# Row sums scaled by the quantisation step before their reciprocal, and one factor instead of two in the GpSimd normalisation

## The chip, the cores and the metric

The kernel runs on one core of one Trainium2 chip. The metric is the device time of one execution in microseconds (us). A run's time is given as the median of several executions; one further execution was profiled, and all rows below come from it.

## What is computed

The reference is one transformer block for each of 128 sequences of 128 tokens with 256 features: self-attention, cross-attention to a context, and a gated feed-forward part, each behind a layer norm. Both attentions have 16 heads of 16 features. Queries, keys, values and the softmax itself are quantised to 8 bits. For this change only the attention matters:

```python
def _fq(x, delta, zp, n_bits):
    xi = _round_ste(x / delta) + zp
    xq = jnp.clip(xi, 0.0, 2.0 ** n_bits - 1.0)
    return (xq - zp) * delta
...
sim = jnp.einsum('bhid,bhjd->bhij', _fq(q, dq, 128.0, 8), _fq(k, dk, 128.0, 8)) * SCALE
attn = jax.nn.softmax(sim, axis=-1)
out = jnp.einsum('bhij,bhjd->bhid', _fq(attn, dw, 0.0, 8), _fq(v, dv, 128.0, 8))
```

The kernel keeps the quantised softmax as whole numbers, round(exp / (sum * dw)), and puts the step `dw` back later in the output projection's weights.

## The kernel before

**Work units.** The 128 sequences are taken in 32 groups of 4. For each sequence and each attention the 16 heads are done in two halves of 8 heads; such a half is called a duo here. There are 512 duos (128 sequences, 2 attentions, 2 halves), numbered in order; sixteen of them belong to one turn of the main loop, which has 16 steps `t`. A duo of index n uses buffer `r = n % 2` of each of the tiles `ex`, `total`, `inv_total`, `pn` and `pt`, so duo n + 2 writes where duo n was.

**A duo's way through the engines.** TensorE writes scores to `S` (PSUM). VectorE takes the negated row maxima (`negmax`, a reduction of 128x1024) and multiplies them to `shift` (128x8). ScalarE makes the exponentials `ex` of 8 heads, 128x128 each, and for some heads the row sums too (table `ACT_SUMS`); VectorE sums the other heads (`row_sum`, writes `total`), then `sum_inverse` writes the reciprocals `inv_total` (128x8). GpSimd (`normalise`) writes the whole numbers into the low bytes of `pn`, 8 instructions of 128x128, float in and uint8 out, each with two per-partition factors: `inv_total` of the head and `inv_delta`, the reciprocal of the step. SyncE then issues one transposing DMA from `pn` to `pt`, and TensorE multiplies `pt` with the values into `O`. Rings of two tie this together: ScalarE may start `ex` of duo n + 2 only when GpSimd has normalised duo n (`norm_done`), and VectorE may overwrite `inv_total` under the same condition.

**Other work.** TensorE, ScalarE and VectorE also do the projections and the feed-forward part as jobs. The table `JOBS` puts them, by hand, into the 16 steps; their results pass through three PSUM banks `L`. GpSimd also does the small layer-norm arithmetic (`ln_rstd`: `neg_mean`, `var_eps`, `rstd`, `offset`) and three additions of a bias row per turn (`with_bias`: `xr`, `xb2`, `xb3`, 128x1024 each).

**What sets the order.** Each engine has its own instruction queue, written in step order by its `body`; semaphores join them. In VectorE's `body`, step t takes for the duo of step t - 1 first `row_sum`, then jobs that `late` names, then `sum_inverse`; behind them come `row_max` and `max_shift` of a coming duo and the casts and jobs. Nothing on an engine passes what stands ahead of it in its queue.

Of the kernel before, what the change touches and what calls it, by code (L numbers as in the profile page):

```python
# [26 lines left out]
F32, F32R, BF16, F16 = mybir.dt.float32, mybir.dt.float32r, mybir.dt.bfloat16, mybir.dt.float16  # L27
I8, U8, U16, I32 = mybir.dt.int8, mybir.dt.uint8, mybir.dt.uint16, mybir.dt.int32
ALU = mybir.AluOpType
# [3 lines left out]
P = 128  # L33
# [121 lines left out]
def build(nc, a, out):  # L155
    ctx = ExitStack()
    with ctx:
        def sb(name, shape, dt):
            return ctx.enter_context(nc.sbuf_tensor(name, shape, dt))

        def sem(name):
            return ctx.enter_context(nc.semaphore(name))
# [12 lines left out]
        delta = sb("delta", [P, 8], F32)  # L175
        inv_delta = sb("inv_delta", [P, 8], F32)
# [38 lines left out]
        negmax = sb("negmax", [P, 2, 8], F32)  # L215
        shift = sb("shift", [P, 2, 8], F32)
        total = sb("total", [P, 2, 8], F32)
        inv_total = sb("inv_total", [P, 2, 8], F32)
        pn = sb("pn", [P, 2, 1024], U16)
        pt = sb("pt", [P, 2, 8, P], F16)  # L220
# [10 lines left out]
        emptied = [sem(f"emptied{b}") for b in range(NL)]  # L231
        scores_done = sem("scores_done"); pv_done = sem("pv_done")
        max_done = sem("max_done"); shift_done = sem("shift_done"); exp_done = sem("exp_done")
        total_done = sem("total_done"); inv_done = sem("inv_done"); norm_done = sem("norm_done")
        pt_in = [sem(f"pt_in{r}") for r in range(2)]; o_done = sem("o_done")
        hi_done = {k: sem(f"{k}_hi") for k in ("ctxT", "ln1T", "ln2T", "ln3T")}
        bn_done = [sem(f"bn_done{s}") for s in (1, 2, 3)]
# [22 lines left out]
        def wait(eng, s, value):  # L260

            if not isinstance(value, int) or value > 0:
                eng.wait_ge(s, value)

        def run(eng, body):

            for i in range(-1, FIRST_FULL):
                body(Iteration(i, i))
            with eng.Fori(FIRST_FULL, NG - 1) as i:
                body(Iteration(i, LOOP))  # L270
            for i in range(NG - 1, NG + 3):
                body(Iteration(i, i))
# [22 lines left out]
        def wait_all_before(eng, it):  # L295

            for b in range(NL):
                wait(eng, emptied[b], used_before(it, b))

        def wait_x2(eng, it):  # L300

            wait_emptied(eng, it, "wo2", 3)
            if it.bank("wo2", 2) != it.bank("wo2", 3):
                wait_emptied(eng, it, "wo2", 2)

        def unit(it, t):

            if it.like == 0:
                return t // 2
            if it.like == NG:  # L310
                return (STEPS * (NG - 1) + t) // 2
            return it.i * (STEPS // 2) + (t - STEPS // 2) // 2
# [354 lines left out]
        def _(dve):  # L667
# [89 lines left out]
            def total_count(it, t):  # L757

                made = [k for k in range(STEPS) if ACT_SUMS[k] < 2]
                done = len([k for k in made if k <= t])  # L760
                half = len([k for k in made if k < STEPS // 2])
                if it.like == 0:
                    return done
                return it.i * len(made) - (len(made) - half) + done - (half if it.like == NG else 0)
# [8 lines left out]
            def sum_inverse(it, t):  # L773
                n, r = it.duo(t), t % 2
                if ACT_SUMS[t] < 2:
                    dve.wait_ge(total_done, total_count(it, t))

                wait(dve, norm_done, n - 1)
                dve.reciprocal(inv_total[:, r, :], total[:, r, :]).then_inc(inv_done, 1)  # L779

            def cast(it, kind, arg):

# [120 lines left out]
            def body(it):  # L903
                for t in range(STEPS):
                    b1, t1 = it.back(t - 1)
                    if b1.has_duo(t1):
                        row_sum(b1, t1)
                    for j in b1.step_jobs(t1):
                        if late(b1, t1, *j):
                            job(b1, *j)  # L910
                    if b1.has_duo(t1):
                        sum_inverse(b1, t1)

                    f, ft = it.ahead(t + 1)
                    if f.has_duo(ft):
                        row_max(f, ft)
                    jobs = [j for j in it.step_jobs(t) if not late(it, t, *j)]
                    turns = 2 if jobs and jobs[0][0].endswith("T") else 0
                    if t % 2 and jobs and jobs[0][0] == "wo1":
                        turns = 1  # L920
                    for j in jobs[:turns]:
                        job(it, *j)
                    if f.has_duo(ft):
                        max_shift(f, ft)
                    for kind, arg in b1.step_jobs(t1):
                        if kind in ("q1", "k1", "q2", "k2"):
                            cast(b1, kind, arg)
                    for j in jobs[turns:]:
                        job(it, *j)
                    layer_norms(it, t)  # L930
# [4 lines left out]
        @block.gpsimd  # L935
        def _(pool):
            pool.memset(ident_f[:, :], 0.0).then_inc(const_pool, 1)
            pool.wait_ge(const_pool, 1)
            pool.affine_select(out=ident_f[:, :], in_=ident_f[:, :], compare_op=ALU.not_equal, fill=1.0, base=0,
                               pattern=[[-1, P]], channel_multiplier=1).then_inc(const_pool, 1)  # L940
            pool.wait_ge(par_done, 1)

            def normalise(it, t):

                n, r, att = it.duo(t), t % 2, t // 8
                pool.wait_ge(inv_done, n + 1)

                wait(pool, pt_in[r], unit(it, t) * 16)
                pool.sem_inc(pool_waited, 1)
                low = pn[:, r, :].bitcast(U8).rearrange("p (h k b) -> p h k b", k=P, b=2)  # L950
                for h in range(8):
                    last = pool.tensor_scalar(low[:, h, :, 0], ex[:, r, h * P:(h + 1) * P],  # L952
                                              inv_total[:, r, h:h + 1], inv_delta[:, 4 * att + 3:4 * att + 4],
                                              ALU.mult, ALU.mult)
                last.then_inc(norm_done, 1)

            def ln_rstd(it, st, g):

                pool.wait_ge(mv_done[st], g + 1)

                wait(pool, norm_x[st], g)
                pool.sem_inc(pool_waited, 1)
                pool.tensor_scalar(neg_mean[:, st, :], mv[:, st, :, 0], -1.0, None, ALU.mult)
                pool.tensor_scalar(var_eps[:, st, :], mv[:, st, :, 1], EPS, None, ALU.add).then_inc(eps_done[st], 1)
                pool.wait_ge(eps_done[st], 2 * g + 1)
                pool.tensor_tensor(rstd[:, st, :], var_eps[:, st, :], minus_half[:, :], ALU.pow).then_inc(eps_done[st], 1)  # L966
                pool.wait_ge(eps_done[st], 2 * g + 2)
                pool.tensor_tensor(offset[:, st, :], neg_mean[:, st, :], rstd[:, st, :], ALU.mult).then_inc(rstd_done[st], 1)

            def with_bias(dst, src, n):  # L970
                return pool.tensor_tensor(dst[:, :, :], src[:, :, :], bias_row[:, n, :].unsqueeze(1).to_broadcast([P, GS, D]),
                                          ALU.add)

            def body(it):
                i = it.i
                for t in range(STEPS):
                    b1, t1 = it.back(t - 1)
                    if b1.has_duo(t1):
                        normalise(b1, t1)
                    if t == 1 and it.has(-1):  # L980
                        ln_rstd(it, 1, i - 1)
                    if t == 4 and it.has(-2):
                        ln_rstd(it, 2, i - 2)
                    if t == 4 and it.has(-1):

                        wait_all_before(pool, it)
                        if it.has(-2):
                            wait_x2(pool, it)
                        with_bias(xb2, xa, 1).then_inc(xb2_done, 1)
                    if t == 5 and it.has(1):  # L990
                        ln_rstd(it, 0, i + 1)
                    if t == 12 and it.has(-2):

                        wait_x2(pool, it)
                        pool.wait_ge(out_done, (i - 2) * 32 + 16)
                        with_bias(xb3, x2, 2).then_inc(xb3_done, 1)
                    if t == 15 and it.has(1):
                        pool.wait_ge(xr_in, (i + 2) * 16)
                        with_bias(xr, xr, 0).then_inc(xb1_done, 1)

            run(pool, body)
# [22 lines left out]
```

## Time and profile before

| what | value |
|---|---|
| median of the runs | 3125.11 us (3123.76 to 3129.17, 3 runs) |
| the profiled execution's own time | 3117.04 us |
| its span, first to last instruction | 3115.2 us |
| mean granted TensorE clock | 0.957 of full speed |

The profiled execution was 8 us, 0.26%, below the median. Its span leaves 1.8 us outside the instructions. A duration read from it is therefore set against 3117.04 us, and the difference that comes out is then taken from the median.

### The profile page before, as it was taken

The page shows a single profiled execution, that of the slowest core. Times are in us where ns is not written, and L with a number is a line of the kernel's source. Part 1 is how long each engine was busy: PE and PEld are TensorE (multiplying, and loading weights), DVE is VectorE, ACT ScalarE, POOL GpSimd, SP SyncE. Part 2 cuts the span into 40 slices and gives each one's busy share as a digit, 9 for nine tenths or more (in the row PEclk, how much of TensorE's full clock was granted, in tenths as well). Part 3 has the DMA queues.
Part 4 walks back from the last instruction along what each step waited for, and adds up shares of the span by engine and source line. Part 5 has one row for each costly group of instructions (what it writes and reads, how often), then busy time and mean ns, then how long its engine had stood idle before and what let it go on. Part 6 is the DMA issues. An engine that isn't in the chain of part 4 may idle for free.

```text
span 3115.2 us, 65505 instructions
## 1 busy us (share of the span) xinstructions
PE 2649.0 (85%) x16476; PEld 1973.3 (63%) x16476; DVE 2129.8 (68%) x4384; ACT 2327.2 (75%) x7930; POOL 2238.5 (72%) x4582
## 2 busy tenths in 40 slices
PE   2567888888888898888898888888888888988888
PEld 2345666666666666666666666666666666666666
DVE  3477777767777767777766777776777777667762
ACT  0467777878777778787787877787888777787772
POOL 0478787778777777877777877877787777777752
PEclk9778999999999999999999999999999999999999
DMA  2233333333333333333333333333333333333321
GB/s 86 48 69 68 66 68 68 68 68 75 68 65 68 75 64 72 72 65 67 72 68 68 75 68 66 69 78 67 66 77 66 68 68 72 62 77 66 70 42 28
DMA packets 617875, 209.88 MB, mean 67 GB/s; under 512 B 548304, under 2 KB 617296, under 8 KB 617296
## 3 DMA queue, kind: packets, MB, share of 16 engines
q1 hardware_dynamic: 617552, 207.06, 31.4%
q14 instruction: 301, 2.47, 0.3%
q8 instruction: 22, 0.36, 0.0%
HBM read 55.99 MB, written 16.78 MB: 23 GB/s over the span
## 4 chain that ended last, share of the span: by engine, by line
PE 32%; ACT 29%; POOL 14%; issue 12%; DVE 7%; DMA 4%; DVEq 0%; SPq 0%; POOLq 0%; ACTq 0%
ACT ex L597 16%; PE L L452 14%; POOL pn L952 12%; PE L L473 10%; ACT L597 5%; DMA pt<-pn 3%; PE S L533 3%; ACT gelu L625 2%; PE L L444 2%; PE O L549 2%; POOL rstd L966 1%; ACT h L632 1%; ACT xin L632 1%; DVE bn L875 1%; DVE negmax L747 1%
## 5 line engine op out<-in xcount | busy, mean ns | idle before, releaser
L952 POOL TENSOR_SCALAR pn<-ex,inv_total,inv_delta 128x128 uint8<-128x128 f32 x4096 | 1849.4, 470 | 677.3 <-DVE inv_total L779 665.7
L597 ACT ACTIVATE ex<-S,shift 128x128 f32<-128x128 f32 x4096 | 1286.4, 391 | 324.3 <-POOL pn L952 312.5
L747 DVE TENSOR_REDUCE negmax<-S 128x8 f32<-128x1024 f32 x512 | 617.5, 1206 | 135.1 <-PE S L533 126.3
L597 ACT ACTIVATION_READ_ACCUMULATOR ex<-S,shift 128x1 f32 x2176 | 510.1, 234 | 0.0
L473 PE MATMUL L<-w,y 128*128 128x256 f32 x2048 | 499.2, 400 | 3.4 <-DVE xb L849 1.7
L473 PEld LDWEIGHTS L<-w,y 128*128 128x128 f32 x2048 | 407.2, 203 | 64.5 <-DVE xb L849 3.1
L452 PE MATMUL L<-hf_hi,w_hi 128*128 128x512 f32 x1024 | 436.4, 426 | 2.0 <-DVE y L844 1.7
L452 PE MATMUL L<-hf_lo,w_hi 128*128 128x512 f32 x1024 | 404.7, 395 | 0.0
L452 PE MATMUL L<-hf_hi,w_lo 128*128 128x512 f32 x1024 | 404.6, 395 | 0.0
L533 PE MATMUL S<-km,qb 32*128 32x256 bf16 x2048 | 206.1, 278 | 222.2 <-ACT ex L597 217.3
L771 DVE TENSOR_REDUCE total<-ex 128x4 f32<-128x512 f32 (+1 forms) x352 | 307.1, 872 | 97.8 <-ACT ex L597 97.8
L549 PE MATMUL O<-pt,vp 128*32 128x128 f16 x4096 | 215.4, 226 | 119.7 <-DMA pt<-pn 115.0
L622 ACT ACTIVATE q<-L,qk_bias 128x512 int8<-128x512 f32 x192 | 133.7, 696 | 230.0 <-PE L L452 229.8
L549 PEld LDWEIGHTS O<-pt,vp 128*32 128x32 bf16 x4096 | 124.0, 97 | 286.1 <-DMA pt<-pn 144.8
L473 PE MATMUL L<-wo,o 128*128 128x256 f32 x1024 | 294.4, 413 | 0.6 <-ACT o L604 0.6
L533 PEld LDWEIGHTS S<-km,qb 32*128 32x128 bf16 x2048 | 59.5, 92 | 344.7 <-ACT ex L597 228.6
L844 DVE SCALAR_TENSOR_TENSOR y<-L,ff_bias,gelu 128x512 f32<-128x512 f32 x256 | 191.3, 748 | 89.0 <-PE L L452 78.5
L452 PEld LDWEIGHTS L<-hf_hi,w_hi 128*128 128x128 f32 x1024 | 192.6, 188 | 68.8 <-issue 26.4
L452 PEld LDWEIGHTS L<-hf_hi,w_lo 128*128 128x128 f32 x1024 | 192.2, 188 | 47.1
L452 PEld LDWEIGHTS L<-hf_lo,w_hi 128*128 128x128 f32 x1024 | 193.0, 188 | 38.8
L473 PEld LDWEIGHTS L<-wo,o 128*128 128x128 f32 x1024 | 194.5, 205 | 35.1 <-issue 1.9
L804 DVE TENSOR_TENSOR hq_lo<-L,hq_hi 128x512 fp32r<-128x512 f32 x192 | 124.3, 685 | 87.9 <-ACT hq_hi L612 87.9
(98 smaller groups left out, 4427.1 us busy)
## 6 DMA issues: line engine op xcount, KB each, us to landing
xin<-in_x SPq DMA_DIRECT2D x32, 512.0 KB, 3.7
xr<-in_x SPq DMA_DIRECT2D x32, 512.0 KB, 3.8
xin<-in_ctx SPq DMA_DIRECT2D x32, 512.0 KB, 3.8
out<-xb SPq DMA_DIRECT2D x64, 256.0 KB, 2.2
pt<-pn SPq DMA_TRANSPOSE x512, 3.1
ex<-in_ff_w SPq DMA_DIRECT2D x2, 1024.0 KB
w<-in_ff_w SPq DMA_DIRECT2D x1, 1024.0 KB, 7.5
ex<-in_a_wq SPq DMA_DIRECT2D x2, 256.0 KB
```

The costliest lines, as they stand in the source:

```text
L444: last = pe.transpose(L[it.bank(kind, c)][:, s * P:(s + 1) * P], src[:, s, c * P:(c + 1) * P], ident_f[:, :])
L452: last = pe.matmul(dst, w(x, c), h(y, c), start=n == 0, stop=n == 3 * blocks - 1)
L473: last = pe.matmul(dst, h(c), w(c), start=c == 0, stop=c == blocks - 1)
L533: last = pe.matmul(S[:, p, c * 256:(c + 1) * 256].rearrange("p (h k) -> p h k", h=2), qb[att][rows, c, s * P:(s + 1) * P], km[att][rows, c ...
L549: last = pe.matmul(O[32 * p:32 * p + 32, c * P:(c + 1) * P], vp[att][:, s, par, 4 * c + p, :], pt[:, r, 4 * q + 2 * c + par, :], start=par ...
L597: last = act.activation(ex[:, r, h * P:(h + 1) * P], S[:, 2 * r + q, (h % 4) * P:(h % 4 + 1) * P], ACT.Exp, bias=shift[:, r, h:h + 1], sca ...
L622: act.activation(q8[:, st, k % 2, :], L[bank][:, :], ACT.Identity, bias=bias).then_inc(emptied[bank], 1)
L747: dve.tensor_reduce(negmax[:, r, :], heads(S[:, 2 * r:2 * r + 2, :].rearrange("p a n -> p (a n)")), AX.X, ALU.max, negate=True).then_inc(m ...
L771: dve.tensor_reduce(total[:, r, 0:m], heads(ex[:, r, 0:m * P]), AX.X, ALU.add).then_inc(total_done, 1)
L804: dve.tensor_tensor(lo[:, arg, :], L[bank][:, :], hi[:, arg, :].bitcast(F32), ALU.subtract).then_inc(emptied[bank], 1)
L844: dve.scalar_tensor_tensor(out=y[:, arg, :], in0=L[bank][:, :], scalar=ff_bias[:, arg:arg + 1], in1=gelu[:, arg % 4, :], op0=ALU.add, op1= ...
L952: last = pool.tensor_scalar(low[:, h, :, 0], ex[:, r, h * P:(h + 1) * P], inv_total[:, r, h:h + 1], inv_delta[:, 4 * att + 3:4 * att + 4], ...
```

## The change

VectorE multiplies the 8 row sums of a duo by the quantisation step `delta` into a new tile `level` (128x8) and takes the reciprocal of that. A semaphore `level_done` stands between the two, since the second reads what the first writes. The 8 GpSimd instructions of the duo then multiply by `inv_total` alone. The new instruction does not wait for `norm_done`; the reciprocal still does.

```diff
+        level = sb("level", [P, 2, 8], F32)
         inv_total = sb("inv_total", [P, 2, 8], F32)
...
-        total_done = sem("total_done"); inv_done = sem("inv_done"); norm_done = sem("norm_done")
+        total_done = sem("total_done"); level_done = sem("level_done"); inv_done = sem("inv_done"); norm_done = sem("norm_done")
...
                 n, r = it.duo(t), t % 2
                 if ACT_SUMS[t] < 2:
                     dve.wait_ge(total_done, total_count(it, t))
+                dve.tensor_scalar(level[:, r, :], total[:, r, :], delta[:, 4 * (t // 8) + 3:4 * (t // 8) + 4], None,
+                                  ALU.mult).then_inc(level_done, 1)
 
                 wait(dve, norm_done, n - 1)
-                dve.reciprocal(inv_total[:, r, :], total[:, r, :]).then_inc(inv_done, 1)
+                dve.wait_ge(level_done, n + 1)
+                dve.reciprocal(inv_total[:, r, :], level[:, r, :]).then_inc(inv_done, 1)
...
                 for h in range(8):
                     last = pool.tensor_scalar(low[:, h, :, 0], ex[:, r, h * P:(h + 1) * P],
-                                              inv_total[:, r, h:h + 1], inv_delta[:, 4 * att + 3:4 * att + 4],
-                                              ALU.mult, ALU.mult)
+                                              inv_total[:, r, h:h + 1], None, ALU.mult)
                 last.then_inc(norm_done, 1)
```

On VectorE, in the main loop at steps 4 and 5, where the queue goes from the last down-projection job (`xb`) through a reciprocal, the next duo's maximum and shift to the next row sum, the kernel before has:

```order
L849 TENSOR_TENSOR xb<-L,xb 128x256
L776 ISA
L779 RECIPROCAL inv_total<-total 128x8
L744 REGISTER_ALU
L747 TENSOR_REDUCE negmax<-S 128x8
L754 TENSOR_SCALAR shift<-negmax,score_scale 128x8
L768 REGISTER_ALU
L771 TENSOR_REDUCE total<-ex 128x4
```

And the changed kernel has there:

```order
L853 TENSOR_TENSOR xb<-L,xb 128x256
L777 ISA
L778 TENSOR_SCALAR level<-total,delta 128x8
L783 RECIPROCAL inv_total<-level 128x8
L745 REGISTER_ALU
L748 TENSOR_REDUCE negmax<-S 128x8
L755 TENSOR_SCALAR shift<-negmax,score_scale 128x8
L769 REGISTER_ALU
L772 TENSOR_REDUCE total<-ex 128x4
```

One instruction is new, ahead of the reciprocal, and everything behind it stands as it stood. The same holds at each of the 512 reciprocals.

On GpSimd, in the main loop where one duo is normalised, then a layer norm's small arithmetic runs and three more duos follow, the kernel before has:

```order
L952 TENSOR_SCALAR pn<-ex,inv_total,inv_delta 128x128 x8
L963 TENSOR_SCALAR neg_mean<-mv 128x4
L964 TENSOR_SCALAR var_eps<-mv 128x4
L965 ISA
L966 TENSOR_TENSOR rstd<-var_eps,minus_half 128x4
L967 REGISTER_ALU
L968 TENSOR_TENSOR offset<-neg_mean,rstd 128x4
```

And the changed kernel:

```order
L956 TENSOR_SCALAR pn<-ex,inv_total 128x128 x8
L966 TENSOR_SCALAR neg_mean<-mv 128x4
L967 TENSOR_SCALAR var_eps<-mv 128x4
L968 ISA
L969 TENSOR_TENSOR rstd<-var_eps,minus_half 128x4
L970 REGISTER_ALU
L971 TENSOR_TENSOR offset<-neg_mean,rstd 128x4
```

The count and order are the same; each of the 4096 `pn` instructions has lost one operand and one operation.

## Rows read from the trace of the kernel before

**Rows 1.** The page: busy time by engine, the last chain by engine and line.

```profile
PE 2649.0 (85%) x16476; PEld 1973.3 (63%) x16476; DVE 2129.8 (68%) x4384; ACT 2327.2 (75%) x7930; POOL 2238.5 (72%) x4582
...
PE 32%; ACT 29%; POOL 14%; issue 12%; DVE 7%; DMA 4%; DVEq 0%; SPq 0%; POOLq 0%; ACTq 0%
ACT ex L597 16%; PE L L452 14%; POOL pn L952 12%; PE L L473 10%; ACT L597 5%; DMA pt<-pn 3%; PE S L533 3%; ACT gelu L625 2%; PE L L444 2%; PE O L549 2%; POOL rstd L966 1%; ACT h L632 1%; ACT xin L632 1%; DVE bn L875 1%; DVE negmax L747 1%
```

**Rows 2.** Waits of all engines: us in total, times, longest us.

```profile
POOL pn L952 <- DVE inv_total L779: 665.7, 287, 23.7
ACT ex L597 <- POOL pn L952: 312.5, 181, 6.6
...
PE O L549 <- DMA pt<-pn: 115.0, 55, 4.2
```

**Rows 3.** The last chain, 1435 to 1456 us: start us, us, what.

```profile
1441.34 0.20 DVE inv_total L779
...
1442.69 2.60 POOL pn L952 x6
...
1445.99 1.14 POOL rstd L966
...
1447.89 1.44 POOL pn L952 x3
...
1451.63 3.04 DMA pt<-pn
...
1454.71 0.41 PE O L549 x8
```

**Rows 4.** The last chain, 1400 to 1600 us, one turn later.

```profile
1533.69 0.20 DVE inv_total L779
```

**Rows 5.** The last chain, 1570 to 1600 us.

```profile
1577.96 0.21 DVE inv_total L779
...
1578.88 2.38 POOL pn L952 x6
...
1582.25 1.28 ACT L597
```

**Rows 6.** Timeline of PE, 1450 to 1456 us: start us, us, instructions, idle before.

```profile
1454.71 0.41 PE L549 MATMUL O<-pt,vp 128*32 128x128 f16 x8 [3.03 <-DMA pt<-pn]
```

**Rows 7.** POOL's groups by form: busy us, mean ns of one, idle before.

```profile
L963 POOL TENSOR_SCALAR neg_mean<-mv 128x4 f32<-128x4 f32 x96 | 22.4, 233 | 107.6 <-DVE mv L880 99.9
...
L939 POOL TENSOR_SCALAR_AFFINE_SELECT ident_f<-ident_f 128x128 f32<-128x128 f32 x1 | 0.3, 292 | 0.2 <-POOL ident_f L937 0.2
L937 POOL MEMSET ident_f<- 128x128 f32 x1 | 0.2, 204 | 0.3 <-POOLq L1014 0.3
...
L1014 POOL MEMSET const-float32-1.0<- 128x1 f32 x1 | 0.1, 98 | 0.0
```

**Rows 8.** Tiles pn and shift: ns of one (min/median/max), first and last start.

```profile
L952 POOL TENSOR_SCALAR pn<-ex,inv_total,inv_delta x4096: 439/450/960, 109.3 to 3052.3; 128x128 uint8<-128x128 f32 x196
...
L754 DVE TENSOR_SCALAR shift<-negmax,score_scale x512: 219/256/1973, 105.7 to 3039.8; 128x8 f32<-128x8 f32 x171
```

**Rows 9.** Timeline, 1737 to 1741 us, two instructions that overlap.

```profile
1737.64 2.40 POOL L971 TENSOR_TENSOR xb<-xa,bias_row 128x1024 f32<-128x1024 f32 x1 [0.21 <-issue]
...
1738.98 1.08 DVE L754 TENSOR_SCALAR shift<-negmax,score_scale 128x8 f32<-128x8 f32 x1
```

**Rows 10.** Timeline, 1460.9 to 1468.2 us, around a with_bias addition.

```profile
1461.19 2.37 POOL L971 TENSOR_TENSOR xb<-xa,bias_row 128x1024 f32<-128x1024 f32 x1 [0.21 <-issue]
...
1461.99 0.19 DVE L779 RECIPROCAL inv_total<-total 128x8 f32<-128x8 f32 x1
1462.10 1.17 DVE L747 TENSOR_REDUCE negmax<-S 128x8 f32<-128x1024 f32 x1
1463.31 0.27 DVE L754 TENSOR_SCALAR shift<-negmax,score_scale 128x8 f32<-128x8 f32 x1
...
1467.95 0.60 ACT L597 ACTIVATE ex<-S,shift 128x128 f32<-128x128 f32 x2
```

## The prediction

> **What bounds the kernel now.** I read the page first. No engine is full: TensorE 85% busy, ScalarE 75%, GpSimd 72%, VectorE 68%, and the chain that ended last is spread in the same way, 32% on PE, 29% on ACT, 14% on POOL, 12% of it on the `pn` line alone [rows 1]. So the kernel is bound by hand-overs between engines, and busy shares say little. What counts is where GpSimd's normalisation is the piece that everyone waits for.
>
> The waits show both sides of it. GpSimd stood idle 287 times, 665.7 us in all, until a reciprocal came: at these places it starts the moment VectorE lets it. ScalarE stood idle 181 times, 312.5 us, until GpSimd had freed `ex`, and TensorE 55 times, 115.0 us, until `pt` had landed [rows 2]. An edit of the reciprocal and an edit of `pn` therefore both lie on paths that are waited for.
>
> The chain in order of time shows the place that comes back in every turn of the loop. From 1441.34 us it runs through one reciprocal, then through GpSimd without a break (8 `pn`, the layer norm's small arithmetic with `rstd`, 8 `pn` again, shown here in their longest pieces), then through the transposing DMA, 3.04 us, to the `O` matmuls at 1454.71 [rows 3]. TensorE was idle 3.03 us ahead of these matmuls [rows 6], so whatever GpSimd gains or loses there, up to 3 us, TensorE gains or loses too. The same reciprocal stands on the chain again at 1533.69 [rows 4], 92.35 us later. There are 512 / 16 = 32 turns; the first and last are only partly like this one, and I count 30. A second place, a reciprocal and 8 `pn` that release ScalarE, is on the chain at 1577.96 [rows 5], but no such piece stands in the turn of rows 3; elsewhere on the chain there may be more.
>
> **What the change costs and gives.** Three terms.
>
> *GpSimd, one factor less.* A `pn` instruction takes 450 ns in the median [rows 8]. No row shows the new form (one operation, one pointer operand, uint8 out), so I bound it. Below: nothing is saved, 0 ns. A loss by dropping an operand and an operation I leave out of the sum, but the upper end of the range has room for some. Above: the only 128x128 instruction on GpSimd that reads one tensor and has no pointer is the affine select, 292 ns [rows 7]; the saving can hardly pass 450 - 292 = 158 ns. In between: a one-operation tensor_scalar without pointers on 128x4 takes 233 ns, so 450 - 233 = 217 ns pay for 124 more elements, for two pointers and for the second operation. The memsets say what elements alone cost, 204 ns for 128 and 98 ns for one, 106 ns [rows 7]. That leaves 111 ns for two operations with their two pointers, above what the small instruction holds already. I give half of it to the operation and the pointer that go: **55 ns** saved for each instruction, 0.44 us for each duo.
>
> *VectorE, one instruction more.* `level` has the kind and shape of `shift` (128x8, floats in SBUF, one pointer factor), whose shortest is 219 ns [rows 8]; with the hand-over that `shift` shows behind `negmax` (1462.10 + 1.17 to 1463.31, 0.04 us [rows 10]) it puts **0.26 us** ahead of the reciprocal. In all 512 x 0.26 = 133 us on VectorE, 68% to 73%. Nothing hides it where GpSimd waits for the reciprocal. Where GpSimd is still busy with the duo before, it is hidden.
>
> *The port.* `shift` at 1738.98 began while GpSimd's addition of 1737.64 ran, and took 1.08 us instead of some 0.22; it ended at 1740.06, just behind the addition's end at 1740.04 [rows 9]. The longest `shift` is 1973 ns [rows 8]. So an instruction of this kind waits until the running GpSimd instruction is over, and `level` will too. The SBUF page of the Trainium skill ("SBUF — State Buffer", section "Who interferes with whom") has this as an exclusive lock on a port pair that GpSimd shares with VectorE's two-port modes, which tensor_scalar can enter; the trace agrees, with the 1.08 us above. Behind a `pn` the wait is below 0.45 us and GpSimd is busy then anyway. Behind a `with_bias` addition it is longer. At 1461.99 the reciprocal now runs in the shade of an addition that ends at 1463.56 [rows 10]: `level` will hold VectorE until then, 1.6 us, the reciprocal ends some 0.2 us later, and GpSimd's next `pn` starts about 0.5 us later than now. Behind it `negmax` and `shift` come 1.8 to 2.0 us later, `shift` ending near 1465.5. ScalarE takes up the next `ex` at 1467.95 [rows 10], 2.4 us after that. So this stall stays hidden; I price it at nothing, and give it a rival.
>
> *The sum.* In each turn 16 `pn` save 16 x 0.055 = 0.88 us and one reciprocal comes 0.26 us later: -0.62 us, over 30 turns **-18.6 us**. The `pn` line holds 12% of 3115.2 us on the chain, 374 us, some 830 instructions at 450 ns [rows 1, 8]. Without the 480 counted, 350 are left, at 55 ns -19 us, against 350 / 8 = 44 reciprocals at 0.26 us, +11. Of the -8 us I take half, **-4 us**, since a second path of ScalarE or TensorE is close beside these. Together -22.6 us, from the profiled 3117.0 us to 3094. That execution lies 8 us below the median, so for the median: 3125.1 - 22 = **3103 us**, 0.7% faster.
>
> The change breaks even where 16 x saving = 0.26 us, at 16 ns, if one reciprocal a turn is on the path; with two or three per 16 to 24 `pn`, near 30 ns.
>
> **A rule that speaks against it.** The `pn` rows differ from the 128x4 row by 217 ns for 124 elements, 1.75 ns each [rows 7, 8]. The page "GPSIMD Engine Reference" of the Trainium skill (section "3.1 Elementwise — side-by-side cycle accounting") says that a body with up to two operations per element is bound by its port, at 1.03 cycles per element, an estimate of 0.86 ns at its 1.2 GHz. By it the second operation is free and the sum has only its cost. The row is twice as long as that, so in this form something beyond the port costs time; whether it is the operation, the pointer or neither, no row tells.
>
> **The rivals.**
>
> *The instruction is not shorter (the other side).* Then the 0.26 us stay. For it: GpSimd's tensor_scalar may spend its time on a loop that is the same for one operation and two. Against: the 111 ns that elements and fixed part leave over. Price: one reciprocal a turn gives +8 us; three a turn (rows 3 and 5 show two places) +23 us; I take +20, **3145 us**. It decides whenever less than 16 to 30 ns are saved. Its upper end adds VectorE's 133 us as far as they lie in its own 7% of the chain (10 us) and the port waits: some 3160. The skill's rule above is this case.
>
> *The port wait reaches ScalarE.* If the `shift` behind a blocked `level` is late for its `ex`, each turn loses at that addition what lies beyond the 2.4 us of spare time; with all three additions of a turn and 0.5 us each beyond it, 30 x 1.5 = 45 us, less the 22 gained: **3148 us**. For it: `shift` rows of 1973 ns. Against: the spare time in rows 10. It needs ScalarE to come within 2 us behind `shift` in every turn.
>
> *The gain is taken up elsewhere.* GpSimd gets faster, but the `O` matmuls wait next for something that ends just ahead of them, and the balance is near zero: **3122 us**. For it: the spread of the chain. Against: 3.03 us of idle TensorE.
>
> *The saving is larger.* At 100 ns a turn gives 16 x 0.1 - 0.26 = 1.34 us, 40 us over 30 turns, with half of what is left some 10 more: **3075 us**.
>
> **How the numbers follow.** Saving of some 35 to 80 ns that reaches the end (forecast): 0.36, its own range 3092 to 3116. Larger saving: 0.10. Break-even or taken up: 0.14. Not shorter: 0.33. Port wait: 0.07. What a measurement can tell here is about 0.2%, 6 us. Faster 0.46 (the forecast and the larger saving), same 0.14, slower 0.40. The range leaves out most of the larger saving and the top of the slower cases: **3082 to 3155 us**.
>
> **What would show each step right or wrong.** The mean of `pn` near 395 ns, or still 450. A row `level` of 0.22 us at its shortest and up to 2 us where it meets an addition. GpSimd's `pn` behind a waited-for reciprocal 0.26 us later, and the stretch of rows 3, from the reciprocal to the DMA, shorter by 0.6 us. TensorE's wait for `pt` shorter, 115 us falling to about 95. If the `pn` mean stays, the prediction is wrong at its first term. If it falls and the time does not, it is wrong on where the gain goes, and a wait for another releaser will stand ahead of the `O` matmuls or of `ex`.

## The result, and the profile after

The changed kernel takes 3460.19 us (median of 4 runs, 3456.11 to 3466.33) against 3125.06 us before: **10.7% slower**, ratio 1.107 with a 95% interval of 1.105 to 1.109. The forecast was 3103 us.

The page of the changed kernel shows where to look; these lines answer to [rows 1].

```profile
span 3455.3 us, 66108 instructions
...
PE 2758.1 (80%) x16476; PEld 2046.0 (59%) x16476; DVE 2336.5 (68%) x4896; ACT 2335.8 (68%) x7930; POOL 2861.9 (83%) x4582
...
POOL 38%; ACT 19%; PE 15%; DVE 12%; issue 12%; DMA 2%; POOLq 1%; DVEq 0%; SPq 0%; ACTq 0%
POOL pn L956 34%; ACT ex L598 11%; PE L L453 7%; PE L L474 5%; ACT L598 4%; DVE level L778 3%; POOL rstd L969 2%; DVE total L772 2%; DMA pt<-pn 2%; ACT gelu L626 1%; PE L L445 1%; DVE bn L879 1%; PE S L534 1%; ACT L626 1%; DVE inv_total L783 1%
```

GpSimd, which was to be relieved, has 623 us more work (2238.5 to 2861.9) with the same 4582 instructions, and its share of the last chain went from 14% to 38%. The rows of the tiles `pn` and `level` (ns of one, min/median/max; first and last start in us) name the instruction:

```profile
L956 POOL TENSOR_SCALAR pn<-ex,inv_total x4096: 597/608/1172, 109.9 to 3391.8; 128x128 uint8<-128x128 f32 x196
...
L778 DVE TENSOR_SCALAR level<-total,delta x512: 193/231/2428, 109.2 to 3387.0; 128x8 f32<-128x8 f32 x171
```

A `pn` that multiplies by one factor takes 608 ns; with two it took 450 [rows 8]. That is 158 ns longer, where 55 ns shorter was forecast. The waits turned over (us, times, longest us); compare [rows 2]:

```profile
ACT ex L598 <- POOL pn L956: 659.6, 290, 7.2
POOL pn L956 <- DVE inv_total L783: 391.5, 212, 23.5
...
PE O L550 <- DMA pt<-pn: 265.3, 103, 5.0
```

ScalarE waits twice as long for GpSimd as before, and TensorE more than twice as long for `pt`; GpSimd waits 274 us less for its reciprocals. The last chain (the work that ended last, followed back) shows it in one piece. In the window 1590 to 1640 us it enters GpSimd ahead of 1589.43 and leaves it, into `ex`, at 1624.72: 35 us in which the end of the kernel hangs on GpSimd's queue alone (`pn`, the layer norm's small arithmetic and one addition). In [rows 3] that stretch was 10 us.

```profile
1589.43 1.78 POOL pn L956 x3
...
1597.70 5.41 POOL pn L956 x9
...
1604.07 4.11 POOL pn L956 x7
...
1612.75 4.69 POOL pn L956 x8
...
1624.72 0.58 ACT ex L598 x2
```

### The profile page after: what moved, and what is told of

Read it like the earlier page. It is cut to its first block, busy times and chain, and to the rows that moved or that the text cites. A ratio compares the mean times of both kernels' runs of the same rounds, so it can differ in the third digit from the quotient of the medians.

```text
span 3455.3 us, 66108 instructions
## 1 busy us (share of the span) xinstructions
PE 2758.1 (80%) x16476; PEld 2046.0 (59%) x16476; DVE 2336.5 (68%) x4896; ACT 2335.8 (68%) x7930; POOL 2861.9 (83%) x4582
## 4 chain that ended last, share of the span: by engine, by line
POOL 38%; ACT 19%; PE 15%; DVE 12%; issue 12%; DMA 2%; POOLq 1%; DVEq 0%; SPq 0%; ACTq 0%
POOL pn L956 34%; ACT ex L598 11%; PE L L453 7%; PE L L474 5%; ACT L598 4%; DVE level L778 3%; POOL rstd L969 2%; DVE total L772 2%; DMA pt<-pn 2%; ACT gelu L626 1%; PE L L445 1%; DVE bn L879 1%; PE S L534 1%; ACT L626 1%; DVE inv_total L783 1%
## 5 line engine op out<-in xcount | busy, mean ns | idle before, releaser
L956 POOL TENSOR_SCALAR pn<-ex,inv_total 128x128 uint8<-128x128 f32 x4096 | 2467.9, 627 | 393.8 <-DVE inv_total L783 391.5
L748 DVE TENSOR_REDUCE negmax<-S 128x8 f32<-128x1024 f32 x512 | 625.6, 1222 | 78.0 <-PE S L534 76.1
L598 ACT ACTIVATION_READ_ACCUMULATOR ex<-S,shift 128x1 f32 x2176 | 496.1, 228 | 0.0
L534 PE MATMUL S<-km,qb 32*128 32x256 bf16 x2048 | 214.2, 287 | 295.1 <-ACT ex L598 237.5
L453 PE MATMUL L<-hf_hi,w_hi 128*128 128x512 f32 x1024 | 445.3, 435 | 2.0 <-DVE y L848 1.7
L550 PE MATMUL O<-pt,vp 128*32 128x128 f16 x4096 | 225.6, 234 | 271.4 <-DMA pt<-pn 265.3
L474 PE MATMUL L<-wo,o 128*128 128x256 f32 x1024 | 308.7, 429 | 1.0 <-ACT o L605 0.6
L778 DVE TENSOR_SCALAR level<-total,delta 128x8 f32<-128x8 f32 x512 | 208.2, 407 | 20.2 <-ACT ex L598 12.2
```

The source lines that it names most:

```text
L453: last = pe.matmul(dst, w(x, c), h(y, c), start=n == 0, stop=n == 3 * blocks - 1)
L474: last = pe.matmul(dst, h(c), w(c), start=c == 0, stop=c == blocks - 1)
L534: last = pe.matmul(S[:, p, c * 256:(c + 1) * 256].rearrange("p (h k) -> p h k", h=2), qb[att][rows, c, s * P:(s + 1) * P], km[att][rows, c ...
L550: last = pe.matmul(O[32 * p:32 * p + 32, c * P:(c + 1) * P], vp[att][:, s, par, 4 * c + p, :], pt[:, r, 4 * q + 2 * c + par, :], start=par ...
L598: last = act.activation(ex[:, r, h * P:(h + 1) * P], S[:, 2 * r + q, (h % 4) * P:(h % 4 + 1) * P], ACT.Exp, bias=shift[:, r, h:h + 1], sca ...
L748: dve.tensor_reduce(negmax[:, r, :], heads(S[:, 2 * r:2 * r + 2, :].rearrange("p a n -> p (a n)")), AX.X, ALU.max, negate=True).then_inc(m ...
```

## The experiments

### A price list of GpSimd's forms

No code of the loop is changed. Behind GpSimd's last work stand, among others:

```diff
+                eight(u8, fac, two, ALU.mult, ALU.mult)
+                eight(u8, fac, 1.0, ALU.mult, ALU.mult)
+                eight(u8, 1.0, 1.0, ALU.mult, ALU.mult)
+                eight(u8, fac, None, ALU.mult)
+                eight(u8, 2.0, None, ALU.mult)
```

`eight` issues 8 instructions `tensor_scalar(out, in, s1, s2, op0, op1)` of 128x128; `fac` and `two` are pointers to per-partition factors.

> The kernel before, with a price list behind GpSimd's last work: 8 instructions of 128x128 of each form (floats in, uint8 out unless said), with two pointers; pointer and constant; two constants; one pointer alone; one constant alone; one pointer, add in place of multiply; multiply by a pointer, add a constant 0; float out with one and with two factors; 128x8 with one and with two factors; a plain copy; 128x1024 with one and with two factors; 128x1024 tensor_tensor to 16-bit float. The output is the reference's. Theory A (what costs is the missing second operation): every form with one operation takes about 608 ns, pointer or constant, multiply or add, and every form with two about 450 ns. Theory B (what costs is the pointer as the only factor): one constant alone takes 450 ns or less, only the forms with one pointer alone take 608 ns. Theory C (it is the conversion to uint8): with float out one factor is not slower than two. If the extra time is per element, 128x8 shows no difference and 128x1024 shows 8 times 158 ns; if it is per instruction, both show 158 ns.

The groups by form, each from its own window, in the order two pointers; pointer and constant; two constants; one pointer; one constant (busy us, mean ns of one, idle before):

```profile
L981 POOL TENSOR_SCALAR pl_u<-pl_x,inv_total 128x128 uint8<-128x128 f32 x8 | 3.5, 459 | 0.1
L981 POOL TENSOR_SCALAR pl_u<-pl_x,inv_total 128x128 uint8<-128x128 f32 x8 | 2.8, 379 | 0.1
L981 POOL TENSOR_SCALAR pl_u<-pl_x 128x128 uint8<-128x128 f32 x8 | 2.1, 307 | 0.1
L979 POOL TENSOR_SCALAR pl_u<-pl_x,inv_total 128x128 uint8<-128x128 f32 x8 | 4.7, 613 | 0.1
L979 POOL TENSOR_SCALAR pl_u<-pl_x 128x128 uint8<-128x128 f32 x8 | 4.0, 536 | 0.1
```

One pointer with an add in place of the multiply took 614 ns; multiply by a pointer and add the constant 0, 382 ns. Then float out with one and with two factors, 128x8 with one and with two, and 128x1024 with one and with two (the last two from the tile's rows, min/median/max):

```profile
L979 POOL TENSOR_SCALAR pl_f<-pl_x,inv_total 128x128 f32<-128x128 f32 x8 | 4.7, 607 | 0.1
L981 POOL TENSOR_SCALAR pl_f<-pl_x,inv_total 128x128 f32<-128x128 f32 x8 | 3.5, 454 | 0.1
L979 POOL TENSOR_SCALAR pl_u<-pl_x,inv_total 128x8 uint8<-128x8 f32 x8 | 2.3, 311 | 0.1
L981 POOL TENSOR_SCALAR pl_u<-pl_x,inv_total 128x8 uint8<-128x8 f32 x8 | 2.6, 357 | 0.1
...
L998 POOL TENSOR_SCALAR pl_u<-pl_x,inv_total x3: 2847/2852/2854, 3127.6 to 3133.5; 128x1024 uint8<-128x1024 f32 x3
L1000 POOL TENSOR_SCALAR pl_u<-pl_x,inv_total x3: 1199/1201/1201, 3136.5 to 3139.1; 128x1024 uint8<-128x1024 f32 x3
```

Theory A holds: it is the missing second operation. Whether the operand is a pointer or a constant, the operation a multiply or an add, the output uint8 or float, one operation is slow and two are fast. A plain copy of 128x128, which has no operation, took 298 ns:

```profile
L977 POOL CAST pl_u<-pl_x 128x128 uint8<-128x128 f32 x8 | 2.0, 298 | 0.1
```

The sizes say how. With one operation an element costs (2852 - 613) / 896 = 2.50 ns, with two (1201 - 459) / 896 = 0.83 ns: three times as fast. A pointer costs 72 to 80 ns for each instruction of 128x128 (459, 379, 307; 613, 536). At 128x8 the row with two operations is 46 ns longer, but it also has one pointer more, and that alone is worth more than 46 ns. With one pointer each, two operations were the faster form at 128x8 too (the rows of `factor`, under the wide kernel below). So the form with one operation was the cheaper one at no size that the runs show.

### Each half of the change by itself

GpSimd's half, in the kernel before:

```diff
-                                              inv_total[:, r, h:h + 1], inv_delta[:, 4 * att + 3:4 * att + 4],
-                                              ALU.mult, ALU.mult)
+                                              inv_total[:, r, h:h + 1], None, ALU.mult)
```

> The kernel before with only the GpSimd half of the change: the pn instructions multiply by inv_total alone, no level on VectorE; the division by the quantisation step is left out of the result. Theory A (the 158 ns that each pn instruction became longer carry the loss): pn 608 ns, and 3125 to about 3430 us, ratio 1.09 to 1.10. Rival (the new VectorE instruction with its waits for the port carries a third or more): 3350 us or less, ratio 1.07 or less.

Measured 3363.46 us, ratio 1.079 (1.076 to 1.081); `pn` 603 ns in the median. This is between the two numbers expected: GpSimd's half carries most of the loss, 243 of 335 us, but not all of it.

VectorE's half:

```diff
-                                              inv_total[:, r, h:h + 1], None, ALU.mult)
+                                              inv_total[:, r, h:h + 1], inv_delta[:, 4 * att + 3:4 * att + 4],
+                                              ALU.mult, ALU.mult)
```

> The changed kernel with pn given its second factor back: VectorE still makes level ahead of the reciprocal, GpSimd multiplies by inv_total and by inv_delta; the step is so divided out twice in the result. Theory A: pn back at 450 ns, and only the 0.26 us ahead of each reciprocal left, +8 to +23 us as predicted for that term, ratio 1.003 to 1.010. Rival (VectorE's part carries a third or more of the loss): +100 us or more, ratio 1.03 or more.

Measured 3181.31 us, ratio 1.020 (1.017 to 1.022), `pn` back at 450 ns. The +61 us are three to eight times what the prediction had for this term, and less than a third of the loss. They lie between the two numbers expected. The two ratios multiplied give 1.100; the remaining 0.7% comes from having both at once, and its cause stays open. The tile's row shows what `level` costs, and the waits what follows (665.7 us, 287 times, before the change [rows 2]):

```profile
L778 DVE TENSOR_SCALAR level<-total,delta x512: 197/231/1700, 105.9 to 3113.1; 128x8 f32<-128x8 f32 x171
...
POOL pn L956 <- DVE inv_total L783: 729.3, 338, 20.5
```

The median is 231 ns, but the longest 1.7 us.

### The change with a second operation that does nothing

```diff
-                                              inv_total[:, r, h:h + 1], None, ALU.mult)
+                                              inv_total[:, r, h:h + 1], 1.0, ALU.mult, ALU.mult)
```

> The changed kernel with a second operation that does nothing: pn multiplies by inv_total and by the constant 1.0. One pointer, two operations; result as the reference's. Theory A (a second operation, whatever its operand, gives back the fast form): pn near 450 ns or somewhat below, time as with level alone, 3130 to 3150 us. Theory B (the pointer pair is what is fast): pn stays near 608 ns and the time near 3460 us.

```profile
L956 POOL TENSOR_SCALAR pn<-ex,inv_total x4096: 365/374/793, 109.8 to 3031.2; 128x128 uint8<-128x128 f32 x196
```

Measured 3086.83 us, ratio 0.989 (0.987 to 0.992): a multiplication by 1.0 makes the changed kernel 373 us faster, and faster than before. Theory A again, with a time below the 3130 to 3150 us that it expected, since the constant also saves the second pointer (450 to 374 ns). Against the kernel with `level` and two pointers, 76 ns less on each `pn` gave 94 us.

### Does level wait for the port?

The first try gave `level` 9 columns, with shapes that were to keep it off the shared port pair.

```diff
-                dve.tensor_scalar(level[:, r, :], total[:, r, :], delta[:, 4 * (t // 8) + 3:4 * (t // 8) + 4], None,
+                dve.tensor_scalar(level[:, r, :], total[:, r, :].rearrange("p (a b) -> p a b", a=3), delta[:, 4 * (t // 8) + 3:4 * (t // 8) + 4], None,
```

> As the kernel with level on VectorE and two factors on GpSimd (3181 us against 3120), with one change: level is written for 9 columns instead of 8, read as 3x3 and written as 9, so that the two sides' outer sizes are odd and unequal; total and level have a ninth column that nobody uses. The step is divided out twice in the result. The Trainium skill, SBUF — State Buffer, section Who interferes with whom, lets tensor_scalar take the shared port pair only in a two-port mode, and VectorE: DVE Perf Modes, section Mode 2x_2P, wants outer sizes that are even, or equal. Theory P (port waits make half or more of the 61 us): no level takes over 0.3 us even beside a GpSimd addition, and the time falls to 3150 us or less, ratio 1.010 or less. Rival L (the 0.33 us of level and hand-over ahead of the reciprocal make it): levels short, the time stays within 15 us of 3181. If levels of 1 to 2 us remain, the edit did not avoid the port and tells nothing of it.

Measured 3181.89 us, ratio 1.018 (1.016 to 1.019), with levels of up to 1704 ns. So `level` still waits, and the edit did not do what it was for. The run tells nothing of the port; it does show that a ninth column costs nothing that can be seen, since the time is that of the kernel with 8 (3181.31 us). The second try put a gap between the rows of the output:

```diff
-        level = sb("level", [P, 2, 8], F32)
+        level = sb("level", [P, 2, 3, 4], F32)
...
-                dve.tensor_scalar(level[:, r, :], total[:, r, :], delta[:, 4 * (t // 8) + 3:4 * (t // 8) + 4], None,
+                dve.tensor_scalar(level[:, r, :, 0:3], total[:, r, :], delta[:, 4 * (t // 8) + 3:4 * (t // 8) + 4], None,
```

> Level on VectorE and two factors on GpSimd (3181 us), again with 9 columns, and level now lies in memory as three rows of 3 with a gap, so that the two sides' shapes cannot be merged into one (in the try before they were: the profile called it 128x9). The step is divided out twice in the result. Theory P (port waits make half or more of the 61 us): no level above 0.3 us, time 3150 us or less. Rival L (level's own 0.33 us ahead of the reciprocal make it): levels short, and the time within 15 us of 3181. Levels of 1 us and more would mean that this shape takes the port all the same.

```profile
L779 DVE TENSOR_SCALAR level<-total,delta x512: 188/215/226, 108.7 to 3084.9; 128x9 f32<-128x9 f32 x171
```

Now the longest of 512 is 226 ns. (The profile names this instruction 128x9 as it did the first try, so the name does not tell the two apart; the gap in memory and the durations do.) Measured 3152.58 us, ratio 1.007 (1.006 to 1.009). How much of the 61 us were port waits depends on the comparison: 29 us by the medians (3181.31 - 3152.58), 38 us by the two ratios (1.0196 and 1.0074), each of which has its own executions of the kernel before. That is about half. The time misses the 3150 us that Theory P wanted by 2.6 us, and Rival L's 15 us by more. What is left, 23 to 32 us, is at or just above the upper end of what the prediction gave the instruction itself. The same edit on `shift`, in the kernel before:

```diff
-        shift = sb("shift", [P, 2, 8], F32)
+        shift = sb("shift", [P, 2, 3, 4], F32)
...
-                dve.tensor_scalar(shift[:, r, :], negmax[:, r, :], score_scale[:, t // 8:t // 8 + 1], None,
+                dve.tensor_scalar(shift[:, r, :, 0:3], negmax[:, r, :], score_scale[:, t // 8:t // 8 + 1], None,
```

> The kernel before with the same edit on shift, the instruction of that kind which it has already: negmax has 9 columns, shift three rows of 3 with a gap. Result as the reference's. If the edit avoids the port, shift falls from a mean of 314 ns to about 230 at most places, 0.08 us less per duo on VectorE; theory: 0 to 20 us less than before, ratio 0.993 to 1.0. Rival: it still waits, mean 300 ns or more, and the ratio is 1.

```profile
L755 DVE TENSOR_SCALAR shift<-negmax,score_scale x512: 206/222/226, 105.3 to 3043.3; 128x9 f32<-128x9 f32 x171
```

Every wait of `shift` is gone, 1973 to 226 ns for the longest, and the time is the same: 3128.18 us, ratio 1.000 (0.999 to 1.001). In the kernel before, ScalarE stood idle for `shift` only 4 times, 10.0 us in all:

```profile
ACT ex L597 <- DVE shift L754: 10.0, 4, 4.9
```

### Other ways to shorten GpSimd's part

First without `level`: GpSimd multiplies the 8 reciprocals itself.

```diff
+                pool.tensor_scalar(factor[:, r, :], inv_total[:, r, :], inv_delta[:, 4 * att + 3:4 * att + 4], None,
+                                   ALU.mult).then_inc(factor_done, 1)
+                pool.wait_ge(factor_done, n + 1)
+                pool.sem_inc(pool_waited, 1)
...
-                                              inv_total[:, r, h:h + 1], inv_delta[:, 4 * att + 3:4 * att + 4],
+                                              factor[:, r, h:h + 1], 1.0,
```

> VectorE as before the change. GpSimd multiplies the 8 reciprocals of a duo by inv_delta itself (128x8, one instruction, some 0.31 us), and its 8 pn instructions then use that factor and the constant 1.0 (374 ns each instead of 450). Result as the reference's. Per duo 8 x 0.076 = 0.61 us saved and 0.35 to 0.4 us added. Theory A (the time follows GpSimd's length per duo, 94 us for 0.61 us as between level with two pointers and level with pointer and constant): 0.2 to 0.25 us less per duo, 30 to 40 us less than before, ratio 0.987 to 0.990. Rival (the first pn of a duo now starts 0.4 us later behind the reciprocal and this is what ScalarE and the transposing DMA wait for): no faster than before, ratio 0.998 to 1.005.

Measured 3095.63 us, ratio 0.991 (0.989 to 0.992): 28 us less than before, close to the 30 to 40 us of Theory A. Then one wide instruction in place of eight:

```diff
-                for h in range(8):
-                    last = pool.tensor_scalar(low[:, h, :, 0], ex[:, r, h * P:(h + 1) * P],
...
+                pool.tensor_scalar(factor[:, r, :], inv_total[:, r, :], inv_delta[:, 4 * att + 3:4 * att + 4], 2.0 ** -24,
+                                   ALU.mult, ALU.mult).then_inc(factor_done, 1)
...
+                last = pool.tensor_tensor(pn[:, r, :].bitcast(F16).rearrange("p (h k) -> p h k", k=P),
+                                          ex[:, r, :].rearrange("p (h k) -> p h k", k=P),
+                                          factor[:, r, :].unsqueeze(2).to_broadcast([P, 8, P]), ALU.mult)
```

> As the run before it, but the 8 pn instructions of a duo become one tensor_tensor of 128x1024 with the factor of each head broadcast, written as 16-bit floats: the factor carries 2 to the -24 too, so that the float's bits are the whole number. The price list has 1.90 us for it, against 3.43 us for 8 old pn. With the factor's 0.4 us some 2.35 us per duo, 1.1 us less. Theory A: at the rate above 160 us less, but other waits take over, 60 to 120 us less than before, ratio 0.96 to 0.98. Rival (VectorE's two-port instructions now wait for up to 1.9 us instead of 0.45): shift and the casts grow, and half or more of the gain goes, ratio 0.98 to 1.0.

```profile
L755 DVE TENSOR_SCALAR shift<-negmax,score_scale x512: 221/848/2141, 102.6 to 3035.5; 128x8 f32<-128x8 f32 x171
...
  DVE shift L755: 256.3, 128
```

Measured 3111.7 us, ratio 0.995 (0.994 to 0.997), the rival's number. A duo's normalisation fell from 3.6 us (8 x 450 ns) to 1.9 us and the factor's 0.27 us, and `shift` took 848 ns in the median; ScalarE stood idle 256.3 us for it, 128 times (last row). That is the prediction's rival of the port wait, met in another kernel.

The two kernels also give the even comparison at 128x8, with one pointer each: first the `factor` of the kernel with eight `pn`, which has one operation, then the `factor` of the wide kernel, which has a second operation with a constant. The form with two is 33 ns shorter in the median.

```profile
L951 POOL TENSOR_SCALAR factor<-inv_total,inv_delta x512: 297/306/912, 109.4 to 3014.8; 128x8 f32<-128x8 f32 x171
...
L951 POOL TENSOR_SCALAR factor<-inv_total,inv_delta x512: 272/273/655, 106.2 to 3044.5; 128x8 f32<-128x8 f32 x171
```

With `shift` made apart:

> The wide kernel (one tensor_tensor of 1.90 us per duo, 3112 us) with shift made apart in this way. In the wide kernel shift took 901 ns in the mean and ScalarE waited 256 us for it. Theory P: shift falls to about 230 ns, the waits for it vanish, and the time falls by 50 us or more, to 3060 us or less, ratio 0.98 or less. Rival: what ScalarE waits for is only renamed, and the ratio stays above 0.99.

```profile
L756 DVE TENSOR_SCALAR shift<-negmax,score_scale x512: 202/222/225, 103.8 to 2952.1; 128x9 f32<-128x9 f32 x171
...
ACT ex L598 <- POOL pn L956: 240.2, 122, 4.2
...
ACT ex L598 <- DVE shift L756: 8.4, 2, 4.9
```

Measured 3031.49 us, ratio **0.969 (0.968 to 0.971)**, the fastest of all, and 80 us from an edit that was worth nothing in the kernel before. ScalarE's waits for `shift` fell from 256.3 to 8.4 us. Much of them came back as waits for `pn` (35.5 us in the wide kernel, 240.2 here), and yet the time fell. The same edit on the kernel with the factor made on GpSimd:

> The kernel with the factor made on GpSimd and the constant 1.0 as second factor (3096 us), with shift made apart in this way. Theory: a few us less than without, 3080 to 3096 us, since a shift waits there for one pn of 0.37 us at most. Rival: 3060 us or less, if the waits of shift were on the path at every step.

Measured 3080.63 us, ratio 0.984 (0.983 to 0.986) against 0.991 without it. The medians are 15 us apart, but the two profiled spans, 3080.2 and 3079.3 us, show no difference (the first is from an execution 14 us below its kernel's median). Whether the edit is worth anything here stays open. Last, the recorded change with its two flaws taken out, the diffs of `level`, `shift` and the constant 1.0 together:

> The change as recorded, with its two flaws taken out: pn has the constant 1.0 as second factor (374 ns instead of 608), level and shift lie apart so that they do not wait for the port. Result as the reference's. From the runs so far: 3087 us with the constant alone, less the 29 us that level apart was worth where pn has two pointers: 3055 to 3070 us, ratio 0.978 to 0.983. Rival: with shorter pn the port waits were already off the path, and it stays at 3085 to 3095 us.

Measured 3077.68 us, ratio 0.984 (0.983 to 0.986), 9 us better than the constant alone by the medians, 16 us by the ratios, and between theory and rival: with `pn` at 377 ns the port waits were worth less than the 29 to 38 us they were worth at 450.

## Why the prediction was wrong

*What bounds the kernel: right.* GpSimd's `pn` was on the path. The loss followed it, and so did the gain when `pn` became really shorter.

*GpSimd, one factor less: this step failed.* The prediction put the saving between 0 and 158 ns and took 55; measured, each `pn` became 158 ns longer. Its sentence "A loss by dropping an operand and an operation I leave out of the sum" is where it went wrong: it took for granted that an instruction that asks for less takes no longer. It had a split of 217 ns into elements, pointers and operations, made from an affine select, memsets and a 128x4 tensor_scalar [rows 7]. None of them is the new form at the new size. The one row with one operation, 233 ns, has 4 elements, and at 2.50 ns each they are 10 ns of it: the slope that makes the form dear cannot be seen there. The split was wrong in its parts as well: the two pointers alone cost 152 ns (459 against 307), and the second operation costs less than nothing (307 ns with it, 536 without).

*How much of `pn` lies on the path: too little.* The sum counted 830 of the 4096 instructions. With the right +158 ns they would have given an estimated 131 us. GpSimd's half of the change by itself, 153 ns longer, lost 243 us, which is the length of some 1590. A longer instruction puts more places on the path: the `pn` line went from 12% of the last chain to 34%.

*A rule that speaks against it.* The page "GPSIMD Engine Reference" of the Trainium skill (section "3.1 Elementwise — side-by-side cycle accounting") has 1.03 cycles per element for up to two operations. The two-operation form agrees: 0.83 ns is an estimated 1.00 cycle at the page's 1.2 GHz. The one-operation form does not: 2.50 ns is an estimated three cycles, and the measurement decides. The prediction held its 1.75 ns for each element against the rule and left open what the surplus was. It was mostly the fixed cost of the two pointers, 152 of the 217 ns.

*VectorE, one instruction more: mis-sized.* Its term was +8 to +23 us; measured +61, of which 29 to 38 are port waits where `pn` has its two factors. Without them it is 23 to 32. The sign named for it came: a `level` of 193 ns at the shortest and 2428 ns at the longest. The hand-over from `level` to the reciprocal is 0.10 us, not 0.04: in the changed kernel `level` at 1609.44 takes 0.22 us and the reciprocal starts at 1609.76.

```profile
1609.44 0.22 DVE L778 TENSOR_SCALAR level<-total,delta 128x8 f32<-128x8 f32 x1
...
1609.76 0.20 DVE L783 RECIPROCAL inv_total<-level 128x8 f32<-128x8 f32 x1
...
1610.39 2.38 POOL L974 TENSOR_TENSOR xb<-xa,bias_row 128x1024 f32<-128x1024 f32 x1 [0.21 <-issue]
...
1611.19 1.60 DVE L755 TENSOR_SCALAR shift<-negmax,score_scale 128x8 f32<-128x8 f32 x1
```

*The port: right in mechanism, wrong in price.* The last two of these rows are the wait itself: `shift` ends at 1612.79, just behind the addition at 1612.77. It was priced at nothing, from one place where ScalarE had 2.4 us to spare [rows 10]; on `level` it cost 29 to 38 us. The prediction had GpSimd's next `pn` 0.5 us later behind a blocked `level`, and asked only whether ScalarE would notice. GpSimd notices by itself:

```profile
1578.19 2.36 POOL L974 TENSOR_TENSOR xr<-xr,bias_row 128x1024 f32<-128x1024 f32 x1
...
1578.93 1.65 DVE L778 TENSOR_SCALAR level<-total,delta 128x8 f32<-128x8 f32 x1
...
1581.20 0.61 POOL L956 TENSOR_SCALAR pn<-ex,inv_total 128x128 uint8<-128x128 f32 x1 [0.64 <-DVE inv_total L783]
```

The addition ends at 1580.55, `level` at 1580.58, and GpSimd has stood idle for 0.64 us when its next `pn` starts. This `level` is also a piece of the last chain, with 1.66 us.

*The rivals.* "The instruction is not shorter" had the right side and the wrong size, 3145 us: a form that is slower was in none of the cases. The break-even of 16 to 30 ns was not tested by a run, since no form lies there.

## What to carry to other kernels

A simpler instruction is not a cheaper one until a row shows that form at that size: on GpSimd, a tensor_scalar with one operation on 128 elements is better written with a second one that does nothing. Where no row shows the form, the bound must be open on both sides, and a price list of some hundred instructions behind the kernel's end settles it in one run. A wait that costs nothing today is not worth nothing: making `shift` apart changed no time in the kernel before and 80 us once another part was faster.

## What the runs showed of the hardware

GpSimd's tensor_scalar: 0.83 ns per element with two operations and 2.50 ns with one, 72 to 80 ns for each pointer at 128x128. VectorE's small tensor_scalar waits for the end of the GpSimd instruction that is running (2.1 us at the longest in the wide kernel, 2.4 us in the changed one), and did not where its output lies in memory with gaps that the input has not (226 ns at the longest). The page "SBUF — State Buffer" of the Trainium skill, section "Who interferes with whom", names the two-port modes as what takes the shared pair. The vanished waits agree with it, though no row shows which mode an instruction ran in. TensorE's mean granted clock was 0.957 before and 0.923 after, and the same 16476 matmuls took 109 us more busy time; its waits in front of `O` had more than doubled. In the fastest kernel it was 0.975 with 2605.7 us. How much of the 335 us this is, the runs do not separate, so the share of the clock in the loss is not shown.
